# Cross attention of a two-item batch: four projections as products of rounded halves instead of plain fp32

## The chip, the cores and the metric

The kernel runs on 1 core of one Trainium2 chip. The metric is the device time of one execution in microseconds (us). The engines are TensorE (PE, its weight loads shown apart as PEld), VectorE (DVE), ScalarE (ACT), GpSimd (POOL) and SyncE (SP), which issues the DMAs.

## The reference

16 sequences of 128 positions and 256 features. One cross attention block with 16 heads of 16 features, then two layers of windowed self attention (8 heads of 64) with a gated feed-forward. The change touches the first line only:

```python
def xattn(query, value, key, Wq_w, Wq_b, Wk_w, Wk_b, Wv_w, Wv_b, Wo_w, Wo_b):   # query (16, 128, 256)
    Q = query @ Wq_w.T + Wq_b                  # 16 heads of 16
    K = key @ Wk_w.T + Wk_b
    V = value @ Wv_w.T + Wv_b
    score = einsum('bhqd,bhkd->bhqk', Q, K) / sqrt(16)
    x = einsum('bhqk,bhkd->bhqd', softmax(score), V)
    return x @ Wo_w.T + Wo_b

x = x + xattn(layernorm(x), ctx_1024, ctx_1024, ...)
x = x + ffn(layernorm(x), ...)                 # 2 layers: local attention, gated feed-forward
```

## The kernel before

The cross attention works on pairs of sequences (8 pairs, `PAIRS`), with all data of a pair in one bank of 128x512: `c` is the half of the 256 features, `b` the sequence in the pair. Each engine has its own program; semaphores tie them. On each engine `x_step(p)` writes out the order of the work by hand: pair p is in the middle (scores, exponentials), its `head` p+1 is being projected, its `tail` p-1 is being finished. A step has two halves, b = 0 and b = 1. `run_steps` unrolls the first and last steps and loops over the middle ones (pairs 2 to 5, two at a time), so the order of instructions is fixed.

Of one pair, in PE's order: `x_scores(p, 0)`; `project_z` (transposes of the normalised x, `z_sb`, into bank 0, and of the context into bank 1); `x_spread(tail)`; `x_guess(p, 1)` (bf16 scores for the row maxima); `project_q(head)` and `project_k(head)`; then b = 1: `x_scores(p, 1)`, `x_output(tail)` (the fourth projection), `x_weighted(p, 0)`, `x_guess(head, 0)`, `project_v(head)`, `x_weighted(p, 1)`.

ACT: in b = 0 the two exponentials of `x_exp`, then copies of the transposes from PSUM (`keep_zT`, `keep_cT`) and of the reciprocals (`keep_R`); in b = 1 `keep_QM` (the masked queries with bias, 4 instructions, into `QM`) and two exponentials. `QM_kept` also frees bank 0 for `x_output`.

DVE: in b = 0 `x_invert(tail)`, `y_first(p-2)`, the maxima `x_max(p, 2)` and `(p, 3)`, `x_normalise(tail)` (writes `xOT`); in b = 1 `keep_K(head)`, `ln_stats`, the maxima `x_max(head, 0)` and `(head, 1)`, `x_residual(tail)`, `keep_V(head)`, `ln_apply` (writes `z_sb` for the next pair).

POOL: the power of the layer norms, the split of the next stage's weights, and the bf16 copies `QM_bf` and `K_bf`, which the guess needs. They stand behind the power that follows `ln_stats`.

The four weights lie in one tile `wx_sb`, loaded by one DMA of 1 MB, and PE multiplies them in plain fp32 with `zT`, `cT` and `xOT`. The later stages already use rounded halves: `split_product` issues three float32r products, high x high, high x low and low x high, from a high half (a copy to float32r) and a low half (the difference).

The last step of the stage is interleaved with the first tiles of the self attention (`final`): `att_transpose_y`, `att_qk`, `att_hT`, `att_squares`. POOL's fill of row 0 of `y_shift` signals `shift_zero`, for which DVE waits before the self attention's steps.

Of the kernel before, what the change touches and what calls it, by code (L numbers as in the profile page):

```python
# [8 lines left out]
P = 128  # L9
# [49 lines left out]
class Signals:  # L59


    def __init__(self, sem):
# [32 lines left out]
        self.cT_ready = sem("cT_ready")  # L95
        self.zT_kept = sem("zT_kept")
        self.cT_kept = sem("cT_kept")
        self.Q_ready = sem("Q_ready")
# [109 lines left out]
def program(nc, x, ctx, wx, bx, bv, bo, watt, scales, rot, wffn, lng, b1, consts, select, out):  # L208
# [27 lines left out]
    held_w = ExitStack()  # L236
    wx_sb = sb("wx_sb", [P, 4 * C2 * D], fp32, held_w)
    V_pad = [sb(f"V_pad{i}", [P, 2, 8, 2, 32], fp32, held_w) for i in range(2)]
    x_E = [sb(f"x_E{i}", [P, 2, C2, 2, P], fp32, held_w) for i in range(4)]
    xOT = sb("xOT", [P, C2, 2, P], fp32, held_w)  # L240
    held_w.close()
# [29 lines left out]

    sx("after_early", [P, 5664])
# [4 lines left out]
    cT = sx("cT", [P, C2, 2, P])  # L277
    x_rden = sx("x_rden", [P, P])
    x_R = sx("x_R", [P, 2 * D])
    x_nm = [sx(f"x_nm{i}", [P, 8], bf16) for i in range(2)]  # L280
# [5 lines left out]
    sx("beside_masked", [P, 4608])  # L286
    zT = sx("zT", [P, C2, 2, P])
    held_x.close()
# [114 lines left out]
    def _(sp):  # L403
        sp.dma_start(x_all[:, 0:2, :], x_dram[:, 0:2, :]).then_inc(g.x_first_loaded, 16)
        sp.dma_start(const_sb[:, :], consts).then_inc(g.consts_loaded, 16)
        sp.dma_start(wx_sb[:, :], wx).then_inc(g.wx_loaded, 16)
        sp.dma_start(ctx_sb[0][:, :, :], ctx_dram[:, 0:2, :]).then_inc(g.ctx0_loaded, 16)
# [37 lines left out]
    def _(pe):  # L445
# [33 lines left out]

        def project_qk(n, to, t):  # L480
# [367 lines left out]
    def _(act):  # L848
# [59 lines left out]

        def y_copy(a, t0):
# [156 lines left out]
    def _(dve):  # L1066
# [27 lines left out]
        def ln_apply(h):  # L1094
# [78 lines left out]
        def x_step(p):  # L1173
# [3 lines left out]
            for b in range(2):  # L1177
# [265 lines left out]
    def _(pool):  # L1443
# [231 lines left out]
```

## Time and profile before

| | us |
|---|---|
| median of 3 runs (lowest, highest) | 832.59 (832.3, 835.75) |
| the profiled execution, its time | 834.43 |
| its span, first to last instruction | 832.7 |
| mean granted clock of PE, as a share of 2.4 GHz | 0.975 |
| PE busy | 752.2 (90%) |
| weight loads of PE | 622.0 (75%) |
| DVE busy | 616.6 (74%) |
| ACT busy | 446.9 (54%) |
| POOL busy | 443.4 (53%) |

The trace is of one execution; the difference between its time and its span lies around the instructions. In a timeline a row is a run of like instructions, with the start of the first, the length of the whole run, and in brackets how long the engine was idle before it and who ended that. fp32 products have two records each, so 8 records are 4 products. The ends of PE's products are modelled and overlap, so that starts are what to subtract.

### The profile page before, as it was taken

Reading aid. Unit: us, or ns where it says so; the run is one execution under the profiler, and the core shown is the slowest. Engines: PE = TensorE matmul, PEld = TensorE weight load, DVE = VectorE, ACT = ScalarE, POOL = GpSimd, SP = SyncE. Lnnn points to the kernel's source line nnn. Section 1 sums busy time; section 2 is a strip of 40 time slices with the busy share of each in tenths; the row PEclk is TensorE's granted clock in tenths of the full one; section 3 lists DMA queues with packets and bytes.
Section 4 is the critical chain, followed back from the end, with each engine's and each line's share of the span. In section 5 each row is a group of like instructions: output and inputs, shape, how many; then the busy total and the mean of one; then the engine's idle time right before and its main releaser. Section 6 shows DMA issues by size and latency. Waiting matters only on the chain. (4 is left out here: it accounts for less than half of the span.)

```text
span 832.7 us, 18363 instructions
## 1 busy us (share of the span) xinstructions
PE 752.2 (90%) x6448; PEld 622.0 (75%) x6480; DVE 616.6 (74%) x1281; ACT 446.9 (54%) x896; POOL 443.4 (53%) x464
## 2 busy tenths in 40 slices
PE   3899999877999999987999898899999997899998
PEld 2688887656877777875878786678777786687787
DVE  3456666568999999995764646899999999557633
ACT  2334444227777777764433333777777777345322
POOL 3414333159899899970220305899899895101200
PEclk9899999899999999999999899999999999999999
DMA  9100000200000000000200200000000000000000
GB/s 308 50 15 16 27 0 1 109 1 1 5 7 6 3 6 6 5 7 8 104 0 0 107 1 1 1 9 4 6 6 4 5 7 8 7 26 0 25 25 26
DMA packets 12591, 19.84 MB, mean 24 GB/s; under 512 B 928, under 2 KB 11648, under 8 KB 11904
## 3 DMA queue, kind: packets, MB, share of 16 engines
q1 hardware_dynamic: 12544, 19.21, 6.7%
q8 instruction: 30, 0.49, 0.2%
q14 instruction: 17, 0.14, 0.1%
HBM read 15.03 MB, written 2.10 MB: 21 GB/s over the span
## 5 line engine op out<-in xcount | busy, mean ns | idle before, releaser
L1506 POOL TENSOR_TENSOR rnorm<-ss,neg_half 128x8 f32<-128x8 f32 x64 | 107.0, 1672 | 6.2 <-POOL ss L1503 1.8
L448 PE MATMUL bank<-att_hi,hT_hi 128*128 128x512 f32 x188 | 82.9, 441 | 5.9 <-DVE hT_lo L1071 5.7
L1513 POOL TENSOR_TENSOR qk<-qk_a,qk_b 128x512 f32<-128x512 f32 x60 | 77.0, 1283 | 0.0
L921 ACT ACTIVATE squares<-bank 128x512 f32<-128x512 f32 x62 | 37.1, 598 | 72.4 <-PE bank L450 72.4
L450 PE MATMUL bank<-att_hi,hT_lo 128*128 128x512 f32 x188 | 74.9, 399 | 0.0
L449 PE MATMUL bank<-att_lo,hT_hi 128*128 128x512 f32 x188 | 74.6, 397 | 0.0
L855 ACT ACTIVATE x_E<-bank_set 128x1024 f32<-128x1024 f32 x32 | 31.0, 1022 | 80.9 <-PE bank_set L535 80.9
L1124 DVE TENSOR_REDUCE x_nm<-bank_set 128x8 bf16<-128x1024 f32 x32 | 37.7, 1220 | 43.6 <-PE bank_set L519 43.6
L1556 POOL TENSOR_SCALAR rstd<-mv 128x4 f32<-128x4 f32 x8 | 1.6, 196 | 125.7 <-DVE mv L1351 125.7
L1519 POOL TENSOR_TENSOR qk<-qk,rnorm 128x512 f32<-128x512 f32 x64 | 66.9, 1045 | 2.9
L448 PE MATMUL bank_set<-ffn_hi,u_hi 128*128 128x256 f32 x192 | 62.5, 326 | 4.0 <-DVE u_lo L1071 4.0
L1071 DVE TENSOR_TENSOR qm_lo<-bank,qm_hi 64x256 fp32r<-64x256 f32 x128 | 53.6, 419 | 12.2 <-ACT k_hi L850 11.2
L1503 POOL TENSOR_SCALAR ss<-ss 128x8 f32<-128x8 f32 x64 | 25.2, 393 | 64.3 <-DVE ss L1241 61.4
L1456 POOL TENSOR_SCALAR rstd<-mv 128x2 f32<-128x2 f32 x16 | 3.1, 192 | 101.8 <-DVE mv L1091 53.5
L449 PE MATMUL bank_set<-ffn_lo,u_hi 128*128 128x256 f32 x192 | 55.7, 290 | 0.0
L450 PE MATMUL bank_set<-ffn_hi,u_lo 128*128 128x256 f32 x192 | 55.6, 290 | 0.0
L850 ACT ACTIVATE p<-E 128x512 f16<-128x512 f32 x64 | 40.3, 630 | 28.1 <-POOL E L1524 28.1
L1524 POOL TENSOR_SCALAR_AFFINE_SELECT E<-E 128x512 f32<-128x512 f32 x64 | 41.2, 644 | 26.0 <-ACT E L946 26.0
L1022 ACT ACTIVATE gel<-bank,b_sb 128x512 f32<-128x512 f32 x24 | 16.5, 688 | 70.4 <-PE bank L450 70.4
L455 PE MATMUL bank_set<-qm_hi,k_hi 128*128 128x256 f32 x128 | 41.7, 326 | 12.5 <-issue 7.3
L1241 DVE TENSOR_REDUCE ss<-squares 128x8 f32<-128x512 f32 x64 | 43.5, 680 | 10.4 <-ACT squares L921 10.1
L1071 DVE TENSOR_TENSOR p<-E,p 128x512 f16<-128x512 f32 x64 | 50.0, 781 | 0.3 <-ACT p L850 0.3
(166 smaller groups left out, 2593.1 us busy)
## 6 DMA issues: line engine op xcount, KB each, us to landing
stage<-in_wffn SPq DMA_DIRECT2D x2, 2176.0 KB, 8.8
stage<-in_watt SPq DMA_DIRECT2D x2, 2048.0 KB, 10.3
ctx_sb<-in_ctx SPq DMA_DIRECT2D x8, 256.0 KB, 2.8
out<-y_all SPq DMA_DIRECT2D x8, 256.0 KB, 2.1
y_shift<-y_all SPq DMA_DIRECT2D x32, 63.5 KB
x_all<-in_x SPq DMA_DIRECT2D x1, 1792.0 KB, 10.2
wx_sb<-in_wx SPq DMA_DIRECT2D x1, 1024.0 KB, 6.8
select_sb<-in_select SPq DMA_DIRECT2D x1, 384.0 KB, 6.1
```

The lines of the kernel that those rows point to most:

```text
L448: nc.tensor.matmul(out_ap, l_hi, r_hi, start=first, stop=False)
L449: nc.tensor.matmul(out_ap, l_hi, r_lo, start=False, stop=False)
L450: return nc.tensor.matmul(out_ap, l_lo, r_hi, start=False, stop=last)
L455: nc.tensor.matmul(out_ap, k_h, q_h, start=True, stop=False)
L850: return nc.scalar.activation(o, i, ACT.Copy)
L1071: return nc.vector.tensor_tensor(o, a, b, ALU.subtract)
L1124: nc.vector.tensor_reduce(x_nm[q % 2][:, :].rearrange("p (i n) -> p i n", i=2), bank_set[q % 2][:, :, :].rearrange("p i (n t) -> p i n t", ...
L1241: nc.vector.tensor_reduce(ss[:, n, :], squares[:, n, :].rearrange("p (h d) -> p h d", h=H), AX.X, ALU.add).then_inc(g.sums_done, 1)
L1506: nc.gpsimd.tensor_tensor(rnorm[:, n, :], ss[:, n, :], neg_half[:, 0:H], ALU.pow).then_inc(g.rnorm_ready, 1)
L1513: nc.gpsimd.tensor_tensor(qk[a.slot][:, n, :], qk_a[:, n, :], qk_b[:, n, :], ALU.add).then_inc(g.qk_sum, 1)
L1519: nc.gpsimd.tensor_tensor(v, v, broadcast(rnorm[:, n, :].unsqueeze(2), [P, H, HD]), ALU.mult).then_inc(g.qk_ready, 1)
L1524: nc.gpsimd.affine_select(out=E[h][:, :, :], in_=E[h][:, :, :], compare_op=ALU.is_ge, fill=0.0, base=0, pattern=[[0, 4], [1, P]], channel_ ...
```

## The change

All four projections use `split_product`. For that the weights and the three activations are split:

- the weights arrive in `wx_raw` (it lies in the half of `y_all` that is not used yet); ACT makes four high parts `wx_hi`, DVE four low parts `wx_lo`, ahead of the first pair; the first `project_q` waits for all of them;
- `zT_high` and `cT_high` replace `keep_zT` and `keep_cT` on ACT, and DVE has `zT_low` and `cT_low` ahead of `x_max(p, 2)`; PE waits for the low parts;
- behind `x_normalise` ACT has `xOT_high` (behind `keep_R`, ahead of `keep_QM`) and DVE `xOT_low`; `x_output` waits for the low part;
- `x_R` and `xOT` move into `y_shift`, so POOL's fill of its row 0 moves behind the last output projection;
- the tiles of the stage are laid out anew.

```diff
         def project_qk(n, to, hi, lo):
...
-                    last = nc.tensor.matmul(v[:, o, :], wx_part(wx_sb, n, c)[:, o * P:(o + 1) * P], t[:, c, :, :],
-                                            start=c == 0, stop=c == C2 - 1)
+                    last = split_product(
+                        v[:, o, :], wx_part(wx_hi, n, c)[:, o * P:(o + 1) * P], wx_part(wx_lo, n, c)[:, o * P:(o + 1) * P],
+                        hi[:, c, :, :], lo[:, c, :, :], c == 0, c == C2 - 1)
...
         def project_q(h):
             if h.j is None and h.c == 0:
-                pe.wait_ge(g.wx_loaded, 16)
-            pe.wait_ge(g.zT_kept, h.times(1, 1))
-            project_qk(0, bank[0], zT).then_inc(g.Q_ready, 1)
+                pe.wait_ge(g.wx_lo_made, 4)
+            pe.wait_ge(g.zT_lo_ready, h.times(1, 1))
+            project_qk(0, bank[0], zT_hi, zT_lo).then_inc(g.Q_ready, 1)
...
         def x_output(t, h):
-            pe.wait_ge(g.xOT_ready, t.times(1, 1))
+            pe.wait_ge(g.xOT_lo_ready, t.times(1, 1))
...
-        def keep_zT(h):
+        def zT_high(h):
             act.wait_ge(g.zT_ready, h.times(1, 1))
             wait(act, g.Q_ready, h.times(1))
-            copy(zT[:, :, :, :].rearrange("p c b t -> p (c b t)"), bank[0]).then_inc(g.zT_kept, 1)
...
+            copy(zT_hi[:, :, :, :].rearrange("p c b t -> p (c b t)"), bank[0]).then_inc(g.zT_hi_ready, 1)
...
+        def xOT_high(t):
+            act.wait_ge(g.xOT_ready, t.times(1, 1))
+            wait(act, g.xout_ready, t.times(1))
+            copy(xOT_hi[:, :, :, :], xOT[:, :, :, :]).then_inc(g.xOT_hi_ready, 1)
+
+        act.wait_ge(g.wx_loaded, 16)
+        for n in range(4):
+            cols = slice(n * 2 * D, (n + 1) * 2 * D)
+            copy(wx_hi[:, cols], wx_raw[:, cols]).then_inc(g.wx_hi_made, 1)
...
                 if heads and b == 0:
-                    keep_zT(head)
-                    keep_cT(head)
+                    zT_high(head)
+                    cT_high(head)
                 if tails and b == 0:
                     keep_R(tail)
+                    xOT_high(tail)
...
+        def zT_low(h):
+            dve.wait_ge(g.zT_hi_ready, h.times(1, 1))
+            wait(dve, g.Q_ready, h.times(1))
+            sub(flat(zT_lo), bank[0], f(flat(zT_hi))).then_inc(g.zT_lo_ready, 1)
...
+        def xOT_low(t):
+            dve.wait_ge(g.xOT_hi_ready, t.times(1, 1))
+            wait(dve, g.xout_ready, t.times(1))
+            sub(flat(xOT_lo), flat(xOT), f(flat(xOT_hi))).then_inc(g.xOT_lo_ready, 1)
...
         ln_stats(Step(0))
         ln_apply(Step(0))
+        for n in range(4):
+            dve.wait_ge(g.wx_hi_made, n + 1)
+            cols = slice(n * 2 * D, (n + 1) * 2 * D)
+            sub(wx_lo[:, cols], wx_raw[:, cols], f(wx_hi[:, cols])).then_inc(g.wx_lo_made, 1)
         dve.wait_ge(g.vectors_loaded, 8 * 16)
...
                 if (head + 1).within(1, PAIRS) and b == 1:
                     ln_stats(head + 1)
+                if heads and b == 0:
+                    zT_low(head)
+                    cT_low(head)
                 if here and b == 0:
                     x_max(p, 2)
                     x_max(p, 3)
...
                 if tails and b == 0:
                     x_normalise(tail)
+                    xOT_low(tail)
...
         run_steps(pool, x_step, 0, PAIRS, 2, PAIRS - 3)
-        nc.gpsimd.memset(y_shift[0:1, :, :], 0.0).then_inc(g.shift_zero, 1)
         pool.wait_ge(g.xPV_ready, 2 * PAIRS)
         pool.wait_ge(g.xout_ready, PAIRS)
+        nc.gpsimd.memset(y_shift[0:1, :, :], 0.0).then_inc(g.shift_zero, 1)
```

## Rows read from the trace of the kernel before

**Rows 1.** Busy time by stretch: busy us (instructions) per engine, granted clock, DMA share, GB/s

```profile
102.00:120.00 18.00, 17.98 (x273) 14.70 (x274) 12.01 (x25) 7.17 (x12) 6.51 (x10) 1.00 0.04 14
```

**Rows 2.** Timeline of PE over one pair: start us, length us, engine, line, out<-in

```profile
101.84 1.99 PE L484 MATMUL bank<-zT,wx_sb 128*128 128x256 f32 x8
...
105.50 1.15 PE L530 MATMUL bank_set<-QM,K 32*128 32x256 f32 x16
...
107.48 1.95 PE L578 MATMUL bank<-wx_sb,xOT 128*128 128x256 f32 x8
109.35 0.43 PE L550 MATMUL bank<-x_E,V_pad 128*32 128x128 f32 x8
...
111.24 0.40 PE L519 MATMUL bank_set<-K_bf,QM_bf 32*128 32x128 bf16 x16
111.57 1.99 PE L503 MATMUL bank<-wx_sb,cT 128*128 128x256 f32 x8
...
117.54 0.66 PE L470 MATMUL bank<-const_sb,z_sb 128*128 128x128 f32 x4
...
119.83 1.13 PE L484 MATMUL bank<-zT,wx_sb 128*128 128x256 f32 x4
```

**Rows 3.** Timeline of DVE over the same pair

```profile
102.07 2.36 DVE L1124 TENSOR_REDUCE x_nm<-bank_set 128x8 bf16<-128x1024 f32 x2 [0.79 <-PE bank_set L519]
...
105.69 0.88 DVE L1106 TENSOR_SCALAR K<-bank,bx_sb 128x256 f32<-128x256 f32 x2 [0.67 <-PE bank L484]
...
111.78 2.36 DVE L1124 TENSOR_REDUCE x_nm<-bank_set 128x8 bf16<-128x1024 f32 x2 [4.15 <-PE bank_set L519]
...
116.76 0.73 DVE L1098 TENSOR_SCALAR z_sb<-x_all,mv,rstd 128x256 f32 x2
...
118.27 1.12 DVE L1158 TENSOR_SCALAR y_all<-x_all,mv,rstd  x2
```

**Rows 4.** Timeline of ACT and of POOL over the same pair

```profile
103.95 1.93 ACT L880 ACTIVATE QM<-bank,bq_sb,const_sb 128x256 f32<-128x256 f32 x4 [1.47 <-PE bank L484]
...
119.02 0.60 ACT L850 ACTIVATE zT<-bank 128x512 f32<-128x512 f32 x1
...
107.83 0.19 POOL L1456 TENSOR_SCALAR rstd<-mv 128x2 f32<-128x2 f32 x1 [5.25 <-DVE mv L1091]
...
109.76 0.62 POOL L1491 CAST K_bf<-K 128x512 bf16<-128x512 f32 x1
```

**Rows 5.** Rounded products and low halves in the feed-forward: timeline, and lengths (min/median/max ns)

```profile
406.70 0.28 PE L448 MATMUL bank_set<-ffn_hi,u_hi 128*128 128x256 f32 x1
...
409.43 0.28 PE L450 MATMUL bank_set<-ffn_hi,u_lo 128*128 128x256 f32 x1
...
L1071 DVE TENSOR_TENSOR u_lo<-u,u_hi x48: 673/682/2692, 396.6 to 821.6; 128x512 fp32r<-128x512 f32 x40, 42x512 fp32r<-42x512 f32 x8
```

**Rows 6.** The start: landing of the weights after issue, then DVE's and PE's timeline

```profile
wx_sb<-in_wx SPq DMA_DIRECT2D x1, 1024.0 KB, 6.8
...
8.79 1.66 DVE L1098 TENSOR_SCALAR z_sb<-x_all,mv,rstd 128x256 f32<-128x256 f32 x2 [1.24 <-POOL rstd L1458]
12.36 0.76 DVE L1167 TENSOR_TENSOR rot_scaled<-rot_scaled,rot_tab 128x256 f32<-128x256 f32 x2 [1.91 <-DMA rot_scaled<-in_scales]
...
12.46 2.86 PE L484 MATMUL bank<-zT,wx_sb 128*128 128x256 f32 x8
...
21.75 0.61 PE L519 MATMUL bank_set<-K_bf,QM_bf 32*128 32x128 bf16 x16 [4.70 <-POOL K_bf L1491]
22.29 3.78 PE L503 MATMUL bank<-wx_sb,cT 128*128 128x256 f32 x8
```

**Rows 7.** Late in the stage: timelines of PE, DVE and POOL

```profile
136.56 0.66 PE L470 MATMUL bank<-const_sb,z_sb 128*128 128x128 f32 x4 [1.05 <-DVE z_sb L1098]
...
137.30 1.50 DVE L1158 TENSOR_SCALAR y_all<-x_all,mv,rstd 128x256 f32<-128x256 f32 x2
...
172.83 1.96 PE L578 MATMUL bank<-wx_sb,xOT 128*128 128x256 f32 x8
...
168.34 1.80 POOL L1496 MEMSET y_shift<- 1x2048 f32 x1
```

More of the change, by code:

```diff
@@ L95, in __init__ @@
         self.cT_ready = sem("cT_ready")
-        self.zT_kept = sem("zT_kept")
-        self.cT_kept = sem("cT_kept")
+        self.wx_hi_made = sem("wx_hi_made")
+        self.wx_lo_made = sem("wx_lo_made")
+        self.zT_hi_ready = sem("zT_hi_ready")
+        self.cT_hi_ready = sem("cT_hi_ready")
+        self.zT_lo_ready = sem("zT_lo_ready")
+        self.cT_lo_ready = sem("cT_lo_ready")
+        self.xOT_hi_ready = sem("xOT_hi_ready")
+        self.xOT_lo_ready = sem("xOT_lo_ready")
         self.Q_ready = sem("Q_ready")
@@ L236, in program @@
     held_w = ExitStack()
-    wx_sb = sb("wx_sb", [P, 4 * C2 * D], fp32, held_w)
+    wx_hi = sb("wx_hi", [P, 4 * C2 * D], f32r, held_w)
     V_pad = [sb(f"V_pad{i}", [P, 2, 8, 2, 32], fp32, held_w) for i in range(2)]
     x_E = [sb(f"x_E{i}", [P, 2, C2, 2, P], fp32, held_w) for i in range(4)]
-    xOT = sb("xOT", [P, C2, 2, P], fp32, held_w)
+    xOT_hi = sb("xOT_hi", [P, C2, 2, P], f32r, held_w)
     held_w.close()
@@ L269, in sx @@
         return sb(name, shape, dt, held_x)
-    sx("after_early", [P, 5664])
+    sx("beside_squares", [P, 1568])
+    zT_lo = sx("zT_lo", [P, C2, 2, P], f32r)
+    cT_lo = sx("cT_lo", [P, C2, 2, P], f32r)
+    sx("beside_qk_b", [P, 1024])
+    wx_lo = sx("wx_lo", [P, 4 * C2 * D], f32r)
     QM = [sx(f"QM{i}", [P, C2, 2, 2, P]) for i in range(2)]
@@ L276, in program @@
     K_bf = [sx(f"K_bf{i}", [P, C2, 2, P], bf16) for i in range(2)]
-    cT = sx("cT", [P, C2, 2, P])
+    cT_hi = sx("cT_hi", [P, C2, 2, P], f32r)
     x_rden = sx("x_rden", [P, P])
-    x_R = sx("x_R", [P, 2 * D])
+    xOT_lo = sx("xOT_lo", [P, C2, 2, P], f32r)
     x_nm = [sx(f"x_nm{i}", [P, 8], bf16) for i in range(2)]
@@ L286, in program @@
     sx("beside_masked", [P, 4608])
-    zT = sx("zT", [P, C2, 2, P])
+    zT_hi = sx("zT_hi", [P, C2, 2, P], f32r)
+    xOT = y_shift[:, 0:4, :].rearrange("p (c b) t -> p c b t", c=C2)
+    x_R = y_shift[:, 4:8, :].rearrange("p n t -> p (n t)")
     held_x.close()
@@ L364, in w2_part @@
         return t[:, W1N + m * D:W1N + (m + 1) * D]
+    wx_raw = y_all[:, 8:16, :].rearrange("p b d -> p (b d)")
     def chooser(j):
@@ L405, in _ @@
         sp.dma_start(const_sb[:, :], consts).then_inc(g.consts_loaded, 16)
-        sp.dma_start(wx_sb[:, :], wx).then_inc(g.wx_loaded, 16)
+        sp.dma_start(wx_raw, wx).then_inc(g.wx_loaded, 16)
         sp.dma_start(ctx_sb[0][:, :, :], ctx_dram[:, 0:2, :]).then_inc(g.ctx0_loaded, 16)
@@ L478, in project_z, with project_qk @@
             last.then_inc(g.cT_ready, 1)
-        def project_qk(n, to, t):
+        def project_qk(n, to, hi, lo):
             v = to.rearrange("p (o n) -> p o n", o=C2)
@@ L489, in project_q @@
             if h.j is None and h.c == 0:
-                pe.wait_ge(g.wx_loaded, 16)
-            pe.wait_ge(g.zT_kept, h.times(1, 1))
-            project_qk(0, bank[0], zT).then_inc(g.Q_ready, 1)
+                pe.wait_ge(g.wx_lo_made, 4)
+            pe.wait_ge(g.zT_lo_ready, h.times(1, 1))
+            project_qk(0, bank[0], zT_hi, zT_lo).then_inc(g.Q_ready, 1)
         def project_k(h):
-            pe.wait_ge(g.cT_kept, h.times(1, 1))
-            project_qk(1, bank[1], cT).then_inc(g.K_ready, 1)
+            pe.wait_ge(g.cT_lo_ready, h.times(1, 1))
+            project_qk(1, bank[1], cT_hi, cT_lo).then_inc(g.K_ready, 1)
         def project_v(h):
@@ L502, in project_v @@
                 for c in range(C2):
-                    last = nc.tensor.matmul(v[:, b, :], cT[:, c, b, :], wx_part(wx_sb, 2, c), start=c == 0, stop=c == C2 - 1)
+                    last = split_product(v[:, b, :], cT_hi[:, c, b, :], cT_lo[:, c, b, :],
+                                         wx_part(wx_hi, 2, c), wx_part(wx_lo, 2, c), c == 0, c == C2 - 1)
             last.then_inc(g.V_ready, 1)
@@ L577, in x_output @@
                 for c in range(C2):
-                    last = nc.tensor.matmul(v[:, b, :], xOT[:, c, b, :], wx_part(wx_sb, 3, c), start=c == 0, stop=c == C2 - 1)
+                    last = split_product(v[:, b, :], xOT_hi[:, c, b, :], xOT_lo[:, c, b, :],
+                                         wx_part(wx_hi, 3, c), wx_part(wx_lo, 3, c), c == 0, c == C2 - 1)
             last.then_inc(g.xout_ready, 1)
@@ L856, in x_exp, with cT_high @@
                                  ACT.Exp, scale=float(XD) ** -0.5).then_inc(g.xE_ready, 1)
-        def keep_zT(h):
+        def zT_high(h):
             act.wait_ge(g.zT_ready, h.times(1, 1))
             wait(act, g.Q_ready, h.times(1))
-            copy(zT[:, :, :, :].rearrange("p c b t -> p (c b t)"), bank[0]).then_inc(g.zT_kept, 1)
-        def keep_cT(h):
+            copy(zT_hi[:, :, :, :].rearrange("p c b t -> p (c b t)"), bank[0]).then_inc(g.zT_hi_ready, 1)
+        def cT_high(h):
             act.wait_ge(g.cT_ready, h.times(1, 1))
             wait(act, g.V_ready, h.times(1))
-            copy(cT[:, :, :, :].rearrange("p c b t -> p (c b t)"), bank[1]).then_inc(g.cT_kept, 1)
+            copy(cT_hi[:, :, :, :].rearrange("p c b t -> p (c b t)"), bank[1]).then_inc(g.cT_hi_ready, 1)
+        def xOT_high(t):
[6 more added lines that the diff above has]
+            copy(wx_hi[:, cols], wx_raw[:, cols]).then_inc(g.wx_hi_made, 1)
         def keep_R(t):
@@ L1100, in ln_apply, with flat, cT_low @@
             last.then_inc(g.z_ready, 1)
+        def flat(t):
+            return t[:, :, :, :].rearrange("p c b t -> p (c b t)")
+        def zT_low(h):
+            dve.wait_ge(g.zT_hi_ready, h.times(1, 1))
+            wait(dve, g.Q_ready, h.times(1))
+            sub(flat(zT_lo), bank[0], f(flat(zT_hi))).then_inc(g.zT_lo_ready, 1)
+        def cT_low(h):
+            dve.wait_ge(g.cT_hi_ready, h.times(1, 1))
+            wait(dve, g.V_ready, h.times(1))
+            sub(flat(cT_lo), bank[1], f(flat(cT_hi))).then_inc(g.cT_lo_ready, 1)
+        def xOT_low(t):
+            dve.wait_ge(g.xOT_hi_ready, t.times(1, 1))
+            wait(dve, g.xout_ready, t.times(1))
+            sub(flat(xOT_lo), flat(xOT), f(flat(xOT_hi))).then_inc(g.xOT_lo_ready, 1)
         def keep_K(h):
@@ L1134, in x_normalise @@
             dve.wait_ge(g.xR_kept, t.times(1, 1))
-            wait(dve, g.xout_ready, t.times(1))
+            wait(dve, g.xOT_lo_ready, t.times(1))
             nc.vector.tensor_tensor(xOT[:, :, :, :].rearrange("p c b t -> p (c b t)"), bank[2], x_R[:, :],
```

## The prediction

> **What bounds the kernel now.** I read the views in this order. First the busy time by stretch: in an undisturbed pair of the cross attention TensorE (PE) is busy 17.98 of 18.00 us at granted clock 1.00, i.e. 2.4 GHz; DVE 12.0, ACT 7.2, POOL 6.5 [rows 1]. So PE sets the pace there, and the change only touches that stage, roughly the first 175 us. Second, PE's timeline over one pair [rows 2]: the start of each piece minus the start before it is what the piece costs. Q and K take 3.66 together (101.84 to 105.50), the output projection 1.87 (107.48 to 109.35), guess 0.33; V's row is as long as Q's, 1.99; Q to Q is 17.99. Third, the other engines in the same pair [rows 3, 4], to see how far ahead of PE each feeder is. The margins are thin: the transposes at 117.54 start straight behind z_sb, which ends at 117.49; K_bf ends at 110.38, and the guess at 111.24 needs it. DVE works without a gap from 111.78 to 119.39 (the maxima of the guess, residual, statistics, V, z_sb, reciprocal, y_first). So PE is busy all the time, but a DVE chain runs level with it in the second half of a pair and POOL is 0.86 us ahead in the first. That decides the case.
>
> **What the change saves on PE.** Each projection is now 12 rounded products of 128x256 in place of 4 plain fp32 ones (8 records). The feed-forward issues the same rounded shape: 24 of them from 406.70, and the one at 409.43 is the 24th, so 2.73/23 = 0.119 us each [rows 5]; 12 are 1.43. Saved: 0.4 on each of Q, K, V and the output, 1.6 us a pair, 13 over 8 pairs if nothing else moved. Bounds: 1.43, and 1.83 (no gain) if weight loads limited them; I take 1.43, the same shape and types.
>
> **What it adds, per pair.** ACT: one copy more (xOT_hi), 0.60 like zT's [rows 4]. DVE: three subtractions of 128x512; the nearest row is u_lo, median 0.68, and I let the next one start 0.60 after its start, an estimate, since runs of DVE instructions overlap a little (x_max from 111.78 would end at 114.14; two K of 256 columns take only 0.88 [rows 3]). zT_low and cT_low stand ahead of x_max of the same pair in DVE's queue, xOT_low ahead of keep_K, and on ACT xOT_high ahead of keep_QM. Call T the start of zT_low. What is queued behind:
>
> - cT_low T+0.60, x_max T+1.20, done T+3.56 (2.36 for two [rows 3]). x_max began 0.2 us after the Q projection before; it now begins 1.2 after T.
> - x_normalise to T+4.15; xOT_hi on ACT to T+4.8; xOT_low on DVE to T+5.5 (0.05 us a hand-over, as from z_sb at 117.49 to PE at 117.54). keep_K, which began at 105.69, now T+5.45 to T+6.3.
> - POOL's rstd follows the start of keep_K by 2.14 (105.69 to 107.83) and K_bf ends 2.55 later (110.38): K_bf ends at T+10.15.
> - PE: Q at T+0.75, K done T+3.6, scores as x_max ends, T+3.6, done with the maxima (1.98, 105.50 to 107.48) at T+5.6. The output must wait for QM_kept: ACT starts QM only behind xOT_hi, T+4.75, 1.93 long, so T+6.7. Before, QM ran at 103.95, hidden under K. The output is 1.43, the weighted sums 1.9: T+10.1. The guess then waits for K_bf: G = T+10.2.
> - From the guess DVE is the chain: 111.24 to the end of y_first, 119.39, is 8.15. V's 0.4 us saved are lost, since the transposes wait for z_sb anyway. Only then can zT_low of the next pair begin: T' = G+8.1.
>
> The period is 18.3 against 18.0: PE does 16.3 us of work in it and waits 2.0 (0.3 before Q, 1.1 before the output, 0.1 before the guess, 0.5 before the transposes). From pair 2 to pair 5 three periods: **+0.9**. In the pair at 136.56 z_sb was late by 1.05 and y_first took 1.50 for 1.12 [rows 3, 7]; PE took up part of that before, now all is on the chain: **+0.7**. From the last head's maxima to the next scores 0.36 more of the QM wait: **+0.4**. The output of pair 6 saves **-0.4**.
>
> **Start.** wx is the third DMA of SP, issued near 2, and lands 6.8 us later [rows 6]; four wx_hi of 0.6 are done by some 11.4, before zT is. DVE is free at 10.45 (z_sb), then four wx_lo: 2.6 clean, 13.05. z_sb there took 0.83 apiece where 0.37 is usual [rows 3, 6], while POOL's fills ran; 0.46 on each of four is the other end, 14.9. Then rot_scaled and bq_sb, some 1.0, which stood at 12.36, then zT_low 0.68: Q starts between 14.8 and 16.6; I take 15.35, nearer the clean end since the fills are over by 13, against 12.46: +2.9. The first Q ran slowly (2.86 for 1.99) and does so again, K gains 0.4; the offset is +2.5 when K is there. The first V took 3.78 for 1.99, about half rate, after 4.70 idle [rows 6]; rounded, 1.43 x 1.9 = 2.7, 1.0 less. **+1.5** at the first scores. Pairs 0 and 1 then gain V's 0.4 and lose it to the new waits; I take 0.
>
> The GPSIMD Engine Reference of the Trainium skill (Specifications) says that GpSimd shares its SBUF interfaces with VectorE and that they contend when a DVE instruction has two SBUF inputs. wx_lo and xOT_low have two. The row of u_lo agrees, with 0.68 median and 2.69 at worst [rows 5]; by the rule the start would lie at its late end, +1.8 over the clean one, where I take +0.5; xOT_low falls where POOL is idle (5.25 before 107.83 [rows 4]), so the rule changes nothing there.
>
> **Tail.** The last output has nothing before it on PE but the chain: xOT, then the projection at 172.83 [rows 7], done at 174.79. In: xOT_hi 0.65 and xOT_low 0.73; out: 0.4 of the projection. **+1.0**, and everything after hangs on this residual on DVE. POOL's fill of y_shift moves behind the last output; 1.80 long [rows 7], it is covered while DVE does the residual, its statistics and the first sums, on which POOL waits next: four kinds of instruction of 0.7 or so, over 2 us; uncovered it costs 1.8. The context reload (SP) and the weight load of the feed-forward only shift with the pairs and land long before use: 0.
>
> **Sum.** 1.5 + 0 + 0.9 + 0.7 + 0.4 - 0.4 + 1.0 = +4.1. The profiled execution has a span of 832.7 and took 834.43; the median of the runs is 832.59. A difference carries over: 836.7 us, +0.5%. Within 0.5% (4.2 us) is about what a measurement of this kernel can't tell from no change.
>
> **Rivals.**
> - *PE stays the bound* (faster). If my hand-over chain is too pessimistic, the 13 come through less 2.5 at the start and 1.4 at the tail: 823.5. For it: PE is the only engine that is full. Against: the new waits of a pair add to 2.0 and the saving is 1.6. It decides below 1.6, for instance if QM is not held behind xOT_hi (1.1 of the 2.0). Half of it would be 828 to 829. 0.13.
> - *The start collides with POOL* : wx_lo takes the late end, or one of them the 2.69 of u_lo: +1.3 to +2 more, 838 to 838.7. 0.18.
> - *The clock falls.* At 22.29 the PE ran at half its rate after an idle 4.70; after 1.05 at 136.56 it did not. My longest wait is 1.1. Were a stretch of 3.8 us in each of 6 pairs to go at 1.2 GHz, each costs 1.9: +11, 847. TensorE: Matmul & The Clock Gate of the Trainium skill (Part 1) says that the clock follows how busy PE has been recently; the row at 22.29 agrees. 0.08.
> - *The products are not faster* (the change does not do what it says): each projection 1.83. Q and K hide under QM's wait, the output's 0.4 goes on the guess: 0.4 in each of 6 pairs, 839. 0.05.
> - *The forecast*: the gain is eaten by the chain ACT, DVE, POOL: 833 to 838.5. 0.56, of which 0.41 lies within 0.5% and 0.15 above.
>
> So faster 0.13, same 0.41, slower 0.46 (0.15 + 0.18 + 0.08 + 0.05). The range leaves out the full gain and the fallen clock and takes in half the gain and the slow products with a late start: 829 to 842.
>
> **What would show it.** In the profile after: 12 products per projection starting 0.119 apart; PE idle before the output, released by ACT's QM or DVE's xOT_lo, about 1 us; PE idle before the transposes released by z_sb, 0.6; the guess released by POOL K_bf; a pair period near 18.3; PE's share of the stage down to about 88% with DVE up by 2 us a pair; the first Q at about 15.3; the last residual near 179. A period under 17.5, or QM before xOT_hi on ACT, would make the prediction wrong on the fast side; a granted clock of 0.5 within the middle pairs on the slow side.

## The result and the profile after

| | before | after |
|---|---|---|
| median of 8 runs, us (lowest, highest) | 833.12 (830.64, 835.75) | 839.35 (838.24, 842.34) |
| ratio of the medians, 95% interval | | 1.0077 (1.0058 to 1.0096) |
| the profiled execution, its time, us | 834.43 | 838.64 |
| its span, us | 832.7 | 836.9 |
| mean granted clock | 0.975 | 0.976 |

The change makes the kernel slower by 0.77%, 6.2 us (4.8 to 8.0); between the two profiled executions it is 4.2. Forecast were 836.7, a range of 829 to 842, and a chance of 0.56 for "the gain is eaten by the chain ACT, DVE, POOL", with slower at 0.46. The median of 839.35 lies above the 833 to 838.5 that the forecast gave to this mechanism, and next to the 839 of the rival "the products are not faster": the number alone can't tell the two apart, the trace and e5 do. Every ratio compares executions in the fast state; the one slow execution, of e9 (1161.79 us at a mean granted clock of 0.56), is left out of its ratio.

First the busy time by stretch, the same stretch as [rows 1] (columns: us of the stretch, busy us and instructions of PE, PEld, DVE, ACT, POOL, then granted clock, DMA share, GB/s):

```profile
102.00:120.00 18.00, 16.51 (x284) 14.46 (x284) 13.35 (x28) 7.46 (x12) 6.18 (x10) 1.00 0.05 15
104.23:122.60 18.37, 17.05 (x291) 14.82 (x289) 13.78 (x29) 7.70 (x13) 6.59 (x9) 1.00 0.05 14
```

PE is no longer full: 16.51 of 18.00, where it was 17.98. DVE is up by 1.3 in this stretch. The second row is one whole pair, from the start of one zT_low to the next: there PE is busy 17.05 of 18.37. PE's timeline of the corresponding pair answers to [rows 2]; T, the start of zT_low, is 104.23 here:

```profile
104.97 0.39 PE L462 MATMUL bank<-zT_hi,wx_hi 128*128 128x256 f32 x1 [0.17 <-DVE zT_lo L1099]
105.20 0.28 PE L463 MATMUL bank<-zT_lo,wx_hi 128*128 128x256 f32 x1
...
108.02 1.15 PE L546 MATMUL bank_set<-QM,K 32*128 32x256 f32 x16
109.09 1.07 PE L551 MATMUL bank_set<-ident_bf,x_nm 128*128 128x128 bf16 x16
111.00 0.35 PE L462 MATMUL bank<-wx_hi,xOT_hi 128*128 128x256 f32 x1 [0.84 <-ACT QM L907]
...
112.59 0.42 PE L566 MATMUL bank<-x_E,V_pad 128*32 128x128 f32 x8
...
114.48 0.40 PE L535 MATMUL bank_set<-K_bf,QM_bf 32*128 32x128 bf16 x16
114.81 0.39 PE L462 MATMUL bank<-wx_hi,cT_hi 128*128 128x256 f32 x1
```

The products start 0.12 apart, and Q and K together take 3.05 from 104.97 to 108.02, where they took 3.66. The output (111.00 to 112.59) takes 1.59 for 1.87, but waits 0.84 for QM and starts 1.91 after the maxima began, where that was 0.91 before. V (114.81 to the weighted sums at 116.44) takes 1.63, and took 1.93. Together the four projections take 6.27 us and not 7.46: 1.2 are saved, not the 1.6 of the forecast. The same pair on DVE, to set beside [rows 3]:

```profile
104.23 0.69 DVE L1099 TENSOR_TENSOR zT_lo<-bank,zT_hi 128x512 fp32r<-128x512 f32 x1
104.83 0.68 DVE L1099 TENSOR_TENSOR cT_lo<-bank,cT_hi 128x512 fp32r<-128x512 f32 x1
105.43 2.34 DVE L1170 TENSOR_REDUCE x_nm<-bank_set 128x8 bf16<-128x1024 f32 x2
107.70 0.68 DVE L1182 TENSOR_TENSOR y_shift<-bank,y_shift 128x512 f32<-128x512 f32 x1
109.07 0.69 DVE L1099 TENSOR_TENSOR xOT_lo<-y_shift,xOT_hi 128x512 fp32r<-128x512 f32 x1 [0.70 <-ACT xOT_hi L867]
109.68 0.87 DVE L1152 TENSOR_SCALAR K<-bank,bx_sb 128x256 f32<-128x256 f32 x2
...
115.02 2.36 DVE L1170 TENSOR_REDUCE x_nm<-bank_set 128x8 bf16<-128x1024 f32 x2 [3.41 <-PE bank_set L535]
119.99 0.72 DVE L1126 TENSOR_SCALAR z_sb<-x_all,mv,rstd 128x256 f32 x2
121.50 1.12 DVE L1204 TENSOR_SCALAR y_all<-x_all,mv,rstd  x2
122.60 0.69 DVE L1099 TENSOR_TENSOR zT_lo<-bank,zT_hi 128x512 fp32r<-128x512 f32 x1
```

`y_shift<-bank,y_shift` at 107.70 is x_normalise: xOT now lies in y_shift. K follows xOT_lo, 5.45 after T; the second run of maxima starts behind the guess, and from there DVE works almost without a gap to the next zT_low: T' = 122.60, a period of 18.37. ACT and POOL in between, to set beside [rows 4]:

```profile
108.41 0.63 ACT L867 ACTIVATE xOT_hi<-y_shift 128x512 fp32r<-128x512 f32 x1 [3.23 <-DVE y_shift L1182]
108.94 1.92 ACT L907 ACTIVATE QM<-bank,bq_sb,const_sb 128x256 f32<-128x256 f32 x4
112.75 1.04 POOL L1543 CAST QM_bf<-QM 128x1024 bf16<-128x1024 f32 x1
113.74 0.62 POOL L1545 CAST K_bf<-K 128x512 bf16<-128x512 f32 x1
```

K_bf ends at 114.36, T+10.13, and the guess follows at 114.48. PE itself comes to the guess at the same time: it issues the weighted sums at 112.59, and they took 1.89 before as well (109.35 to 111.24). So two paths end at the guess within about 0.1 us of each other, PE's own, which is late by the wait for QM, and the one from DVE's K through POOL's K_bf.

The start, beside [rows 6], in one timeline of several engines:

```profile
8.45 2.19 ACT L867 ACTIVATE wx_hi<-y_all 128x512 fp32r<-128x512 f32 x4 [6.37 <-DMA y_all<-in_wx]
8.71 2.21 POOL L1524 MEMSET qm_hi<- 128x512 f32 x4
8.79 1.66 DVE L1126 TENSOR_SCALAR z_sb<-x_all,mv,rstd 128x256 f32<-128x256 f32 x2 [1.24 <-POOL rstd L1512]
10.37 2.48 DVE L1099 TENSOR_TENSOR wx_lo<-y_all,wx_hi 128x512 fp32r<-128x512 f32 x4
14.05 0.68 DVE L1099 TENSOR_TENSOR zT_lo<-bank,zT_hi 128x512 fp32r<-128x512 f32 x1
14.88 0.55 PE L462 MATMUL bank<-zT_hi,wx_hi 128*128 128x256 f32 x1 [2.34 <-DVE zT_lo L1099]
24.25 0.62 PE L535 MATMUL bank_set<-K_bf,QM_bf 32*128 32x128 bf16 x16 [4.63 <-POOL K_bf L1545]
```

The end of the stage, beside [rows 7] and its output at 172.83:

```profile
177.22 0.69 DVE L1099 TENSOR_TENSOR xOT_lo<-y_shift,xOT_hi 128x512 fp32r<-128x512 f32 x1 [0.70 <-ACT xOT_hi L867]
177.97 0.39 PE L462 MATMUL bank<-wx_hi,xOT_hi 128*128 128x256 f32 x1 [1.19 <-DVE xOT_lo L1099]
...
179.70 0.69 DVE L1189 TENSOR_TENSOR x_all<-bank,x_all 128x512 f32<-128x512 f32 x1 [1.78 <-PE bank L464]
179.79 1.80 POOL L1552 MEMSET y_shift<- 1x2048 f32 x1 [7.61 <-PE bank L464]
```

How much later than before each pair's second scores start shows where the time came in: +1.40 in pair 0, then +1.23, +1.78, +2.18, +2.52, +2.90, +3.64 in pair 6 and +4.04 in pair 7; the last residual is at 179.70 against 174.83, +4.87.

### The profile page after: what moved, and what is told of

Read it like the earlier page. It is cut to its first block and busy times, and to the rows that moved or that the text cites. A ratio compares the mean times of both kernels' runs of the same rounds, so it can differ in the third digit from the quotient of the medians.

```text
span 836.9 us, 18717 instructions
## 1 busy us (share of the span) xinstructions
PE 745.7 (89%) x6608; PEld 623.1 (74%) x6608; DVE 633.1 (76%) x1309; ACT 452.9 (54%) x908; POOL 442.6 (53%) x464
## 5 line engine op out<-in xcount | busy, mean ns | idle before, releaser
L1099 DVE TENSOR_TENSOR qm_lo<-bank,qm_hi 64x256 fp32r<-64x256 f32 x128 | 53.6, 419 | 13.6 <-ACT k_hi L867 12.6
L462 PEld LDWEIGHTS bank<-att_hi,hT_hi 128*128 128x128 f32 x188 | 36.4, 194 | 18.8 <-DVE hT_lo L1099 8.4
## 6 DMA issues: line engine op xcount, KB each, us to landing
stage<-in_watt SPq DMA_DIRECT2D x2, 2048.0 KB, 10.2
```

Source lines behind the costliest of these rows:

```text
L462: nc.tensor.matmul(out_ap, l_hi, r_hi, start=first, stop=False)
L1099: return nc.vector.tensor_tensor(o, a, b, ALU.subtract)
```

## The experiments

Each ran beside the kernel before on the same chip, in groups of four kernels. "Period" is from one pair's second scores to the next pair's, over the middle pairs of the profiled execution. Before it is 18.0, after 18.4. Each profile is of one execution, so a period and a median need not agree to the last us.

| label | median us | ratio to before (95%) | period, us |
|---|---|---|---|
| e1_qm_first | 839.0 | 1.0087 (1.0055 to 1.0119) | 18.5 |
| e2_qm_k_first | 834.05 | 1.0029 (1.0007 to 1.0051) | 17.75 |
| e3_start | 838.08 | 1.0080 (1.0052 to 1.0108) | 18.4 |
| e4_no_lows | 827.5 | 0.9945 (0.9920 to 0.9970) | 17.9 |
| e5_plain | 845.22 | 1.0158 (1.0121 to 1.0195) | 19.0 |
| e6_qk_pool | 832.43 | 1.0008 (0.9985 to 1.0031) | 17.9 |
| e7_best | 830.06 | 0.9976 (0.9953 to 0.9998) | 17.92 |
| e8_before_order | 828.18 | 0.9933 (0.9902 to 0.9963) | 18.0 |
| e9_apart | 827.05 | 0.9962 (0.9940 to 0.9984) | 17.43 |
| e10_fills | 839.76 | 1.0114 (1.0084 to 1.0145) | 18.4 |
| e11_all | 825.85 | 0.9942 (0.9922 to 0.9962) | 17.43 |
| e12_before_fills | 825.81 | 0.9941 (0.9915 to 0.9968) | 18.0 |

The kernel before measured 831.5 beside the first four, 832.31 beside the next four and 830.1 beside the last four, so ratios are to be compared, not medians, across groups.

**e1 and e2: which hand-over holds the pair?** In e1 ACT makes QM ahead of xOT_hi; in e2 DVE also makes K ahead of xOT_lo.

```diff
                 if heads and b == 1:
                     keep_QM(head)
+                    if tails:
+                        xOT_high(tail)
...
                 if tails and b == 0:
                     keep_R(tail)
-                    xOT_high(tail)
+                    if not heads:
+                        xOT_high(tail)
```

and in e2 alone, on DVE, likewise:

```diff
                 if heads and b == 1:
                     keep_K(head)
+                    if tails:
+                        xOT_low(tail)
```

> The changed kernel with one order turned on ACT: where a head is there, keep_QM stands ahead of xOT_high again. Theory (a pair is set by the chain DVE keep_K, POOL K_bf, guess): the wait of the output for QM, 0.84 us in the middle pairs of the changed kernel, goes, but the guess still waits for K_bf, so the pair stays at 18.35 us; only the last head gains: 838.8 us against 839.35. Rival (the wait for QM itself makes the pair longer): 0.8 to 1.1 us less in each of 6 to 7 pairs: 832 to 834.

> As e1, and on DVE keep_K stands ahead of xOT_low. Theory (keep_K and K_bf set the guess): K_bf ends some 0.7 us earlier, the pair is 17.7 us, 6 pairs: 835 us. Rival (the sum of DVE's work sets the pair, whatever its order): 838 to 839.

In e1 the output's wait is gone, but K now stands behind an xOT_lo that comes later itself (111.29), and PE waits at the guess instead:

```profile
111.90 0.87 DVE L1155 TENSOR_SCALAR K<-bank,bx_sb 128x256 f32<-128x256 f32 x2
112.04 0.39 PE L462 MATMUL bank<-wx_hi,xOT_hi 128*128 128x256 f32 x1
115.95 0.62 POOL L1548 CAST K_bf<-K 128x512 bf16<-128x512 f32 x1
116.67 0.41 PE L535 MATMUL bank_set<-K_bf,QM_bf 32*128 32x128 bf16 x16 [1.05 <-POOL QM_bf L1546]
```

The named releaser is QM_bf, but K_bf ends later, at 116.57, and the guess follows that. The period did not shrink (18.5). In e2 K starts right behind x_normalise (108.31, 0.68 long) and the wait at the guess shrinks:

```profile
108.91 0.86 DVE L1155 TENSOR_SCALAR K<-bank,bx_sb 128x256 f32<-128x256 f32 x2
114.47 0.41 PE L535 MATMUL bank_set<-K_bf,QM_bf 32*128 32x128 bf16 x16 [0.26 <-issue]
```

Period 17.75, 0.65 less than after, and a median 5.0 us below that of e1 in the same group. So the wait for QM is real but shadowed by the one for K_bf: taking away the first alone gains nothing, and both together give 0.65 a pair. What K ahead of xOT_lo would give alone was not run; as the two paths end together in after, it can't be said which is the larger loss.

**e3: the start.** Each projection waits only for its own part of the weights (2, 3 and 4 for K, V and the output). DVE makes two of the weights' low parts, zT_lo and cT_lo, and then bq_sb, the other two low parts and rot_scaled.

```diff
-                pe.wait_ge(g.wx_lo_made, 4)
+                pe.wait_ge(g.wx_lo_made, 1)
...
+        weights_low((0, 1))
+
+        def rest_of_start():
+            dve.wait_ge(g.vectors_loaded, 8 * 16)
...
+            weights_low((2, 3))
...
                     zT_low(head)
                     cT_low(head)
+                if p.j is None and p.c == -1 and b == 0:
+                    rest_of_start()
```

> The changed kernel with a shorter start: the first Q waits for its own weight part alone, K, V and the output for theirs; DVE makes the low parts of Q and K first, then the halves of the activations, then the masked bias, the other two low parts and rot_scaled. Theory (the start costs what DVE does ahead of the first Q, 14.88 against 12.46): Q at 13.1, 1.8 us less in all: 837.5 us. Rival (POOL's load of the next weights at 24 us, or K_bf, sets the start anyway): no change, 839.3.

From the first transposes to the second scores of pair 0 it takes 23.5 us, and 25.6 in after: 2.1 gained. The first transposes themselves started at 13.11 in this profile and at 10.60 in after's, because z_sb of pair 0 took 4.17 us (see the last section), so that the second scores came at 36.63 here and at 36.20 in after: in these two executions nothing was gained. The ratios of e3 (1.0080) and of after (1.0077) don't differ: the 2.1 are a reading of the trace and not shown in the medians.

**e4 and e5: the gain without the DVE work, and the DVE work without the gain.**

In e4 (zT_low, cT_low and xOT_low gone from DVE; the high half stands in for the low one, so the low part of the activations is left out of the result):

```diff
-            project_qk(0, bank[0], zT_hi, zT_lo).then_inc(g.Q_ready, 1)
+            project_qk(0, bank[0], zT_hi, zT_hi).then_inc(g.Q_ready, 1)
```

In e5, in all four projections (the low parts are made and not read):

```diff
-                    last = split_product(
-                        v[:, o, :], wx_part(wx_hi, n, c)[:, o * P:(o + 1) * P], wx_part(wx_lo, n, c)[:, o * P:(o + 1) * P],
-                        hi[:, c, :, :], lo[:, c, :, :], c == 0, c == C2 - 1)
+                    last = nc.tensor.matmul(v[:, o, :], f(wx_part(wx_hi, n, c)[:, o * P:(o + 1) * P]), f(hi[:, c, :, :]),
+                                            start=c == 0, stop=c == C2 - 1)
```

> The changed kernel without the low halves of the activations: each product takes the high half in their place (12 products per projection as before, the value loses the low part), so DVE has no zT_low, cT_low, xOT_low and PE waits for ACT alone. The start keeps its four wx_lo. Theory (the hand-overs over DVE eat the gain): pair 17.8 us, held now by QM behind xOT_hi, 831 us, 8 less than the changed kernel. Rival (the rounded products give PE nothing): PE's projections take 1.8 us each, 835 us or more.

> The changed kernel with all its halves and waits, but each projection is the 4 plain fp32 products of the kernel before, on the high halves (the value loses the low parts; the low halves are made and not read). So this is the cost of the change without its gain. Theory: the projections lie under waits for the most part (QM, K_bf, z_sb), so that only 0.4 us a pair is lost against the changed kernel, and 1.5 at the start and tail: 843 to 844 us. Rival (PE is still the bound in the changed kernel): 1.6 us a pair more, 852.

In e4 the same 12 products run, with no subtraction of activations on DVE: 17.9 a pair, and 827.5 (831 was expected: the total fell more than its periods explain, about 11 us below after where seven periods give 3.5; its profiled execution, 831.82, is among its longest, and the rest is open). What is left of the output's wait is QM behind xOT_hi on ACT: its line has [0.60 <-ACT QM L907]. In e5 all splitting stays and the products are plain, 19.0 a pair:

```profile
110.01 1.99 PE L498 MATMUL bank<-zT_hi,wx_hi 128*128 128x256 f32 x8 [0.46 <-DVE zT_lo L1096]
116.04 1.97 PE L592 MATMUL bank<-wx_hi,xOT_hi 128*128 128x256 f32 x8 [0.24 <-ACT QM L904]
```

So the splitting alone costs 1.0 a pair (19.0 against 18.0), and of the 1.2 that the rounded products save on PE (7.47 here, 6.27 in after) only 0.6 comes through (18.4 against 19.0; 0.4 was expected). The rival "the products are not faster" is out.

**e6 and e7: POOL's order, and all of it.** e6 is e2 with QM_bf and K_bf ahead of the power of the layer norm on POOL. e7 adds e3's start and moves y_first from before zT_low into DVE's idle stretch ahead of the guess.

```diff
-            if (head + 1).within(1, PAIRS):
-                ln_power(head + 1, rstd[:, 0:2], mv[:, 0:2, 1:2].squeeze(2), g.var_ready, g.eps_added, g.rstd_ready)
             if heads:
...
+            if (head + 1).within(1, PAIRS):
+                ln_power(head + 1, rstd[:, 0:2], mv[:, 0:2, 1:2].squeeze(2), g.var_ready, g.eps_added, g.rstd_ready)
```

and in e7 also, on DVE:

```diff
-                if (p + (-2)).within(0, PAIRS) and b == 0:
+                if (p + (-2)).within(0, PAIRS) and b == 0 and not heads:
                     y_first(p + (-2))
...
                     x_max(p, 3)
+                if (p + (-2)).within(0, PAIRS) and b == 1 and heads:
+                    y_first(p + (-2))
```

> As e2, and on POOL the copies QM_bf and K_bf stand ahead of the power of the next layer norm, which waits for ln_stats. Theory: K_bf ends at T+7 (T: start of zT_low), the guess is reached at T+9.0 by PE alone, the pair is 17.2 us: 832 us, level with the kernel before. Rival (z_sb is then late, because its power is): pair 17.7 as in e2, 835.

> e6 and e3 together, and y_first moved on DVE into the idle stretch ahead of the maxima of the guess, so that zT_low need not wait behind it. Theory: pair 17.05 us, the start 1.8 less: 828 us, 5 less than the kernel before. Rival (PE's clock or a wait not seen takes it): 833 or more.

Both periods missed: 17.92 in each, where 17.2 and 17.05 stood. That e6's median, 832.43, is the 832 expected is luck: what it gains over e2 lies at the start, where the guess of pair 0 comes at 24.26 and not at 26.85, and PE then runs at full clock (1.00 from 24 to 28). A new collision is in e7's trace:

```profile
101.44 1.04 POOL L1563 CAST QM_bf<-QM 128x1024 bf16<-128x1024 f32 x1 [3.48 <-ACT QM L913]
101.82 1.20 DVE L1108 TENSOR_TENSOR xOT_lo<-y_shift,xOT_hi 128x512 fp32r<-128x512 f32 x1
103.08 0.39 PE L462 MATMUL bank<-wx_hi,xOT_hi 128*128 128x256 f32 x1 [0.35 <-DVE xOT_lo L1108]
```

xOT_lo takes 1.20 instead of 0.69 while POOL casts QM_bf. The GPSIMD Engine Reference of the Trainium skill (Specifications) says that the two engines contend when a DVE instruction has two SBUF inputs, and xOT_lo has two. This case agrees: in after the casts ran later and the trace had 0.69, in e6 the casts lie as in e7 and xOT_lo has 1.20 (at 105.88). K_bf, the cast behind, then runs beside xOT_lo and takes 1.07 instead of 0.62.

**e8: the same two moves without any halves.** The kernel before, with e7's order on POOL and e7's place of y_first; plain products.

> The kernel before (plain fp32) with the two order changes that have nothing to do with the halves: QM_bf and K_bf ahead of the power on POOL, y_first in DVE's idle stretch. Theory (PE sets the pair there): no change, 833 us, pair 17.9 to 18.0. Rival (the gain of e7 comes from the order and not from the products): 828.

The pair stays at 18.0, as expected of a pair that PE fills, but the total was expected unchanged and fell by 0.67%. That is the rival of 828 which stood beside the expectation. The gain is at the start: in before K_bf of pair 0 stood on POOL behind the power for pair 1, which waits for DVE's statistics. These rows are of e8, then the stretch around V in before, then in e8:

```profile
19.12 0.62 POOL L1491 CAST K_bf<-K 128x512 bf16<-128x512 f32 x1
19.88 0.41 PE L519 MATMUL bank_set<-K_bf,QM_bf 32*128 32x128 bf16 x16 [1.95 <-POOL K_bf L1491]
```

```profile
22.00:26.00 4.00, 4.00 (x24) 2.62 (x12) 2.36 (x2) 0.00 (x0) 2.28 (x3) 0.50 0.20 72
```

```profile
20.00:24.00 4.00, 3.47 (x43) 2.45 (x36) 3.67 (x8) 0.00 (x0) 0.90 (x2) 1.00 0.74 302
```

The guess starts at 19.88, not 21.75 [rows 6], PE idles 1.95 ahead of it and not 4.70, and its 16 products take 0.41 there and not 0.61. By the second scores of pair 0 4.2 us are gained (30.61 against 34.80), and only 1.9 of them are the earlier guess. The other 2.3 are the clock: in before the granted clock is at 0.50, i.e. 1.2 GHz, from 21.1 to 27.9, behind the idle 4.70; in e8 it stays at 1.00, V takes 1.99 and not 3.78, and the first scores follow 2.86 after the guess and not 4.25.

**e9: the collision taken out.** e7, with POOL's QM_bf waiting for xOT_lo.

```diff
                 wait_apart(pool, g.QM_kept, head.times(1, 1), g.wait_carried)
+                if (p + (-1)).within(0, PAIRS):
+                    wait_apart(pool, g.xOT_lo_ready, p.times(1), g.wait_carried)
```

> e7, and POOL's QM_bf waits for xOT_lo, so that the subtraction with two SBUF inputs no longer runs beside POOL's cast. In e7 xOT_lo took 1.20 us there against 0.69, the output waited 0.35 for it, and the pair was 17.92 and not 17.05. Theory (that collision is most of the miss): xOT_lo 0.69, pair 17.4 us, 827 us. Rival (PE's own order sets the pair): 17.9 us and 830.

```profile
100.27 0.69 DVE L1108 TENSOR_TENSOR xOT_lo<-y_shift,xOT_hi 128x512 fp32r<-128x512 f32 x1
101.13 1.04 POOL L1565 CAST QM_bf<-QM 128x1024 bf16<-128x1024 f32 x1 [4.74 <-DVE xOT_lo L1108]
```

xOT_lo is back at 0.69, the output does not wait, and the pair takes 17.43: the half microsecond was the contention. It is a reading of the traces; the ratios of e7 (0.9976) and e9 (0.9962) don't differ. PE is still not full in e9: it waits 0.49 for z_sb before the transposes and 0.17 for zT_lo before Q.

**e10, e11, e12: the fills at the start.** POOL's eight fills of qm_hi and qm_lo move behind its first step: e10 does this to after, e11 to e9, e12 to e8.

```diff
-        for t in (qm_hi, qm_lo):
-            for i in range(2):
-                for h in range(2):
-                    last = nc.gpsimd.memset(f(t[i][h][:, :, :, :]), 0.0)
-        last.then_inc(g.qm_zeros_made, 1)
...
         x_step(Step(-1))
+        for t in (qm_hi, qm_lo):
...
```

> The changed kernel with POOL's eight fills of qm_hi and qm_lo moved from the first layer norm to the end of POOL's first step, where POOL waits for a DMA. z_sb of the first pair took 1.66 us in some profiles and 4.17 in others, beside those fills. Theory (z_sb is shut out by the fills, wx_lo is not): z_sb 0.73 always, the first Q at 14.9 or before always, where it was 2.5 later in the runs with 4.17: 838 us. Rival (something else stretches z_sb, a DMA say): 4.17 comes again, 839.4.

> e9 with the fills moved as in e10. Theory: 825 us, 1 to 2 less than e9, as the first Q is then bound by z_sb and the transposes. Rival: as e9.

> e8 (plain fp32 projections, QM_bf and K_bf ahead of the power, y_first in the idle stretch) with the fills moved as in e10: what the order alone gives without any halves. Theory: 826.5 us, 1.5 less than e8 and 1 to 2 more than e11, which would be what the rounded products are worth once their hand-overs are off the path. Rival (the products are worth nothing even then): e11 and e12 the same.

In e10 z_sb is clean, but DVE then waits for the DMA of rot_scaled, which stands ahead of zT_lo:

```profile
8.65 0.73 DVE L1126 TENSOR_SCALAR z_sb<-x_all,mv,rstd 128x256 f32<-128x256 f32 x2 [1.24 <-POOL rstd L1512]
13.94 0.76 DVE L1217 TENSOR_TENSOR rot_scaled<-rot_scaled,rot_tab 128x256 f32<-128x256 f32 x2 [2.15 <-DMA rot_scaled<-in_scales]
15.71 0.55 PE L462 MATMUL bank<-zT_hi,wx_hi 128*128 128x256 f32 x1 [4.24 <-DVE zT_lo L1099]
```

The first Q is at 15.71, later than in after, and nothing is gained: 839.76, where 838 was expected. In e11 and e12, in one group, the ratio goes to 0.9942 and 0.9941. They are the same order on POOL and of y_first with and without halves (e11 also has the orders that only halves need), and their medians tie; the intervals leave room for about 2 us either way. In the two profiled executions e11 is 0.4 behind at the second scores of pair 0 (30.82 against 30.43), 3.5 ahead at those of pair 7 (150.35 against 153.83) and 1.6 ahead at the last residual (167.12 against 168.69).

## Why the prediction was right, point by point

- **The chain.** The forecast's marks after T were, predicted and measured: maxima T+1.20 and 1.20; K T+5.45 and 5.45; output T+6.7 and 6.77; K_bf done T+10.15 and 10.13; the guess T+10.2 and 10.25; the next zT_low 8.1 and 8.12 after the guess. Period 18.3 and 18.37. The waits on PE: before the output 1.1 and 0.84, before the transposes 0.5 and 0.31, before Q 0.3 and 0.17. They came out smaller because twelve products took 1.52 to 1.63 to the next piece, not 1.43: the scores start at T+3.79 and not T+3.6, which shortens the idle before the output, and V's 1.63 shortens the one before the transposes. e1 and e2 show the causes by moving instructions, e4 and e5 by taking one side away. That the guess waits for K_bf is half right: PE is there at the same time.
- **The saving.** 0.119 a product held, but a projection of twelve costs 0.1 to 0.2 more than 12 times that: its first product takes about 0.2 to the next one, and so does its last to the next piece. The 1.6 a pair was 1.2. It hardly moved the forecast of the period, because the chain sets it and not PE's sum: the new waits were mis-sized by as much (about 1.5 and not 2.0 by the starts). e5 against after gives what comes through, 0.6 of 1.2 a pair.
- **The start.** +1.5 forecast, +1.40 measured; the first Q at 14.88 and not at 15.35. Part of the hit is luck: Q was late by 2.42 and not 2.9, but Q and K gained nothing (the products from 15.23 to 18.43 start 0.21 apart and not 0.12), where 0.4 stood, so that the guess is late by 2.50 as forecast. The late end did not come: the four wx_lo took 2.48 with fills of POOL beside them.
- **The pairs.** From pair 0 to pair 2 the forecast had 0 and the measured is +0.38: pair 1 already ran by the chain. The three periods from pair 2 cost 1.12 and not 0.9, the late z_sb 0.74 (0.7 forecast), the wait of the last head 0.40 (0.4), the output of pair 6 gave back 0.25 (0.4).
- **The tail.** +1.08 to +1.0. POOL's fill was covered: it ended at 181.59, and POOL's next work was waiting for DVE until 182.21.
- **The sum.** 1.40 + 0.38 + 1.12 + 0.74 + 0.40 - 0.25 + 1.08 = 4.87 at the last residual, where the forecast had 4.1. The mechanism was right and the sizes were low by 0.8, half of it in the first pairs.
- **What the sum did not hold.** PE busy at 88% of a pair was forecast, 93% is shown (17.05 of 18.37): the saving is 0.4 smaller, and the modelled ends count part of the waits as busy. And behind the stage the offset moves with the clock. These windows are of before and then of after, 190 to 204:

```profile
190.00:204.00 14.00, 11.45 (x81) 9.32 (x81) 13.27 (x27) 10.71 (x25) 13.23 (x14) 0.93 0.00 1
```

```profile
190.00:204.00 14.00, 11.29 (x47) 8.62 (x47) 8.68 (x18) 7.87 (x18) 9.84 (x10) 0.66 0.00 1
```

  After ran this stretch at a mean granted clock of 0.66, before at 0.93; the offset (how much later than in before the same instruction starts) rises from 4.9 at 185 to 8.7 at 196, is 7.15 from 209 to 358, 5.6 to 6.0 in the first feed-forward, where before was the one with the lower clock (0.89 against 1.00 from 388 to 404), and 4.2 to 4.3 from 485 to the end. In every profile here two to four stretches at 0.50 lie between 170 and 218, at other places each time. They add up to about 6.8 us in before and e8 and to 13.6 or more in all the others, e12 without halves among them. So after's rise against before in this stretch is a matter of one execution each; that after loses more by them on the mean is possible and was not shown. Of the 6.2 us between the medians 4.9 are read from the stage; the other 1.3 lie inside the interval and stay open.

**The rivals.** "PE stays the bound" was to decide below 1.6 us of new waits. With most of the waits moved away (e9, e11) part of it comes through: 17.43 a pair, 0.57 below before, about 4 over seven pairs. Yet the medians of e11 and e12 tie. In the profiled executions e11 loses 0.4 at the start and 1.9 in the tail of what its pairs gain, and part of the 1.9 is the clock: it is at 0.50 from 149.5 to 156.3 in e11 and only from 154.7 to 158.1 in e12. The profiled execution of e12, 828.15, is also one of its longer ones. So no worth of the halves in total is shown even in the best order found, and what e12 gains over before, 0.6%, comes without them, most of it at the start (4.4 us by the second scores of pair 0). "The start collides" did not come through wx_lo. "The products are not faster" is excluded by the 0.119 and by e5, though its 839 is the nearest number. "The clock falls" did not come within the pairs, where it was 1.00.

## What to carry to other kernels

An engine that is busy all the time may have neighbours that run level with it: before pricing what it saves, follow what each added instruction pushes back in its own queue, and through how many hands the product goes before the full engine needs it. When a wait is removed and nothing is gained, look for the second one in its shadow (QM's was 0.84, K_bf's was behind it), and try both edits together. And run the reordering without the change as well: here its median was as low as the best one with the change.

## What the runs showed of the hardware that was not expected

**Fills of POOL and a short DVE instruction.** z_sb of the first pair, two instructions of 256 columns from SBUF to SBUF, takes 0.73 alone. Beside the eight fills it took 1.66 in before, after, e7 and e8, 4.17 in e1 to e6, and 1.20 in e9:

```profile
8.68 1.92 POOL L1527 MEMSET qm_hi<- 128x512 f32 x4
8.76 4.17 DVE L1129 TENSOR_SCALAR z_sb<-x_all,mv,rstd 128x256 f32<-128x256 f32 x2 [1.24 <-POOL rstd L1515]
13.08 1.09 PE L484 MATMUL bank<-const_sb,z_sb 128*128 128x128 f32 x4 [13.08 <-DVE z_sb L1129]
```

This is e1: z_sb ends only behind the last fill, and the first transposes come at 13.08 instead of 10.60. Where z_sb took 1.66, four of the fills took 2.21 and not 1.92. What decides between the two wasn't found. With the fills moved it took 0.73 in e10, e11 and e12.

**Which instruction contends.** Beside the same fills wx_lo, with two SBUF inputs, kept its 0.62 apiece; beside a cast on POOL, which reads SBUF as well, xOT_lo took 1.20 for 0.69 and the cast kept its 1.04. By the rule as cited for e7 wx_lo should have suffered too, and it did not. So it was not enough to know that a DVE instruction has two inputs: the fills hurt the one with one input, the cast the one with two. The 2.69 of u_lo [rows 5] is of the second kind: it starts at 409.14 in before, beside POOL's att_lo, a subtraction that reads SBUF (408.67, 2.61 long). In these rows the later one ends about half a microsecond behind the end of the earlier one, as if it had waited for it: xOT_lo 0.54 behind the cast in e7, K_bf 0.47 behind xOT_lo, u_lo 0.55 behind att_lo.

**Spread of the runs.** The twelve runs of e12 lie in two bunches, seven from 821.5 to 827.02 (mean granted clocks 0.983 to 0.985) and five from 828.05 to 829.66 (0.977 to 0.984); the profiled one is of the second bunch. Those of e11 all lie between 824.27 and 827.25. The 29 runs of before beside them reach from 827.56 to 834.33, and e8 (8.9) and e4 (7.9) are wider, while the twelve runs or fewer of the other kernels with halves spread over 2.4 to 5.8. So that e11 and e12 tie is said of their medians. Why the spreads differ was not tried.
